# Building the source one-hots of pass 0 two blocks ahead and behind the picks

## What was changed

`hot_sources` is no longer called first in the block for the next block, but after the block's picks, for the block after the next. Its waits for the store of the buffer's former content and for its keys are counted one round further. Two builds stand ahead of the pass instead of one, and the last loop step has none.

```diff
-            def edge_pass(p, extra=None):
+            def edge_pass(p, extra=None, ahead=None):
...
                             if p.kind != "matvec":
                                 pick_block(p, nt, nh, (lambda: item_hots(p, t, h, 1)) if building else None)
+                        if ahead and not final:
+                            ahead(t, h, False)
                         m = msg[h]
...
             def hot_sources(t, h, first):
 
                 if not first:
-                    dve.wait_ge(k_stored[h], t * 16)
-                dve.wait_ge(k_b[h], t * 16 + 16)
+                    dve.wait_ge(k_stored[h], t * 16 + 16)
+                    dve.wait_ge(k_b[h], t * 16 + 32)
+                else:
+                    dve.wait_ge(k_b[h], 16)
...
             def extra(t, h, first, final):
 
-                if h == 0:
-                    hot_sources(t, 1, first)
-                elif not final:
-                    hot_sources(t + 1, 0, False)
                 if not first:
...
             hot_sources(0, 0, True)
-            edge_pass(PASSES[0], extra)
+            hot_sources(0, 1, True)
+            edge_pass(PASSES[0], extra, hot_sources)
```

## The computation

```
A = edge_emb[edge_type].reshape(-1, 16, 16)
h_src = features[edge_src]
msg = einsum('emh,eh->em', A, h_src)
m = segment_sum(msg, edge_dst, num_segments=3125)
```

## Baseline

| what | value |
|---|---|
| time, median of three runs | 4437.59 us (4425.74 to 4439.22) |
| the profiled execution | 4434.66 us, its span 4432.9 us |
| TensorE matmul busy | 3374.6 us (76% of the span) |
| DVE busy | 2940.5 us (66%) |
| GpSimd busy | 2536.6 us (57%) |
| stretch 290 to 410 us, inside pass 0: PE / DVE / GpSimd busy | 98.91 / 93.17 / 99.00 of 120 us |

### One profiled run, no edit

The page is one execution under the profiler, slowest core; times in us unless marked ns, Lnnn a source line. Parts: engine busy times, 40 slices in busy tenths (PEclk is TensorE's granted clock), DMA queues, the critical chain, the costliest instruction groups (busy, mean ns, idle before and its releaser), DMA issues.

```text
span 4432.9 us, 92238 instructions
## 1 busy us (share of the span) xinstructions
PE 3374.6 (76%) x33723; PEld 2963.6 (67%) x33723; DVE 2940.5 (66%) x4359; ACT 703.5 (16%) x1305; POOL 2536.6 (57%) x2285
## 2 busy tenths in 40 slices
PE   5878877588888578888656777776777778486987
PEld 4777777577777467777545777775777777443554
DVE  5777777698989879899945666663566666332222
ACT  1222222000000000000012333331233333100000
POOL 3888887577777667777636555555655555500000
PEclk9888888599999789999858898886888988797978
DMA  2344343132333133333212222221222222484637
GB/s 82 113 116 118 107 122 102 30 76 75 76 76 76 27 76 78 75 76 76 51 35 62 77 85 79 81 77 33 80 77 77 84 78 75 157 333 175 231 138 299
DMA packets 223334, 438.90 MB, mean 99 GB/s; under 512 B 77434, under 2 KB 156990, under 8 KB 223240
## 3 DMA queue, kind: packets, MB, share of 16 engines
q1 hardware_dynamic: 127813, 413.58, 27.1%
q0 software_dynamic: 73152, 21.24, 5.3%
q10 hardware_dynamic: 22275, 2.77, 0.4%
HBM read 302.34 MB, written 134.90 MB: 99 GB/s over the span
## 4 chain that ended last, share of the span: by engine, by line
PE 37%; DVE 23%; issue 17%; POOL 13%; DMA 7%; DVEq 2%; SPq 1%; ACT 1%; POOLq 0%; ACTq 0%
PE ps L925 17%; POOL rows L658 9%; DVE tmp L1233 6%; PE ps L1108 5%; DVE msg L1258 3%; PE ps L980 3%; POOL ends L683 3%; DVE msg L1265 3%; DMA runs<-folded 3%; DVE hot_src L1568 2%; PE ps L940 2%; PE ps L919 2%; PE ps L970 2%; PE ps L862 2%; DMA rows<-table,slot 1%
## 5 line engine op out<-in xcount | busy, mean ns | idle before, releaser
L658 POOL DMA_INDIRECT rows<-tableR,slot x1156 | 1414.0, 1223 | 856.5 <-DVE slot L1193 375.8
L925 PE MATMUL ps<-x,hot_src 125*128 125x128 bf16 (+1 forms) x17748 | 1547.1, 245 | 0.0
L925 PEld LDWEIGHTS ps<-x,hot_src 125*128 125x128 fp8e4 x17748 | 1397.5, 107 | 6.2
L658 POOL DMA_INDIRECT rows<-table,slot x952 | 913.3, 959 | 378.0 <-issue 293.7
L1209 DVE TENSOR_REDUCE rows<-ps 128x32 f32<-128x288 f32 (+1 forms) x816 | 421.6, 517 | 688.3 <-PE ps L925 676.0
L996 PE MATMUL ps<-wn,attr 97*128 97x256 bf16 x4896 | 633.1, 282 | 177.3 <-DVE prod L1258 157.6
L919 PE MATMUL ps<-away,code 128*128 128x144 bf16 x1972 | 497.5, 252 | 229.4 <-DVE hot_src L1568 125.4
L996 PEld LDWEIGHTS ps<-wn,attr 97*128 97x128 bf16 x4896 | 476.2, 101 | 281.9 <-issue 212.0
L1233 DVE TENSOR_TENSOR tmp<-prod,flags 128x1536 bf16<-128x1536 bf16 x240 | 404.9, 1729 | 13.7 <-ACT flags L761 13.7
L919 PEld LDWEIGHTS ps<-away,code 128*128 128x128 fp8e4 x1972 | 222.5, 113 | 258.7 <-issue 245.7
L1108 PE MATMUL ps<-wide,xs 125*48 125x480 bf16 (+2 forms) x1500 | 329.1, 380 | 83.6 <-DVEq L1731 74.2
(11 more groups left out here) (299 smaller groups left out, 3470.3 us busy)
## 6 DMA issues: line engine op xcount, KB each, us to landing
wide<-adj SPq DMA_DIRECT2D x45, 3000.0 KB, 16.3
hot_src<-hots SPq DMA_DIRECT2D x68, 624.0 KB
attr<-hiddens SPq DMA_DIRECT2D x68, 576.0 KB
sums<-flat SPq DMA_DIRECT2D x170, 192.0 KB, 1.9
hot_src<-hots SPq DMA_DIRECT2D x68, 480.0 KB
hots<-hot_src SPq DMA_DIRECT2D x34, 768.0 KB, 3.8
adj<-attr SPq DMA_DIRECT2D x30, 750.0 KB, 3.3
adj<-ends SPq DMA_DIRECT2D x30, 750.0 KB, 3.2
```

Source lines behind the costliest of these rows:

```text
L658: pool.indirect_dma_start(out=rows[h][:, c, 0:p.width], out_offset=None, in_=p.table[:, :], in_offset=bass.IndirectOffsetOnAxis(ap=slot[h] ...
L925: i = nc.tensor.matmul(o[:, c, :, q0:q0 + qn], hot_src[h][0:PN, at:at + P], x3[:, d, j, :, q0:q0 + qn], start=False, stop=(j == 2 and d == ...
```

## Expected

The prediction took GpSimd, full with gathers in pass 0, to bound the block: 5 us gained over 34 blocks with slowing unchanged, put at 8 us with slightly less, so 4437.6 - 8 = 4430 us, range 4398 to 4456 us.

## Measured

Change in run time: -0.92%.

The changed kernel takes 4392.82 us (median of four runs, 4388.9 to 4398.35) against 4435.76 us before (four runs). The ratio is 0.9908, 95% interval 0.9888 to 0.9928: 41 us faster, by the interval 32 to 50 us. That is faster than the predicted range of 4398 to 4456 us.

What follows compares the result with a forecast made beforehand.

Steps and rivals of the forecast that it cites:

- TensorE can then have its first two groups ready, and DVE and TensorE alone would get 0.5 to 1 us faster a block.: Pass 0: build off the block's head, picks ready before DVE asks; without GpSimd a block gains 0.5 to 1 us.
- the waits for the third and fourth group: Pass 0: DVE's waits for later pick groups, said to come from the two pick buffers and to stay.
- GpSimd stops even that; with the slowing unchanged, a block can fall by 0.15 us only.: Pass 0: 69 gathers fill GpSimd's 120 us; only 0.15 us a block can go, 5 us over 34 blocks.
- 8 us for the whole pass: Pass 0: estimated saving with a little less gather slowing beside the moved build, giving 4430 us.
- a branch near the measured time: Pass 0: if the moved build slows gathers 1 us a block less, the time is near 4400 us.

## Review

### Why the prediction was wrong

**The main cause.** The one-hot build stood between DVE and TensorE at the head of the block: TensorE could start its picks only when it ended, and DVE, which reached its picks later, waited 0.38, 1.83 and 1.83 us for them. Behind the picks the build runs while DVE asks TensorE for nothing. TensorE then has two groups ready, DVE frees the pick buffers earlier, and its waits are 1.35 and 1.83 us. Over two blocks the waits of DVE for picks fell from 8.0 to 6.4 us; DVE's busy time fell from 31.96 to 31.55 us, a new wait in front of the build took 0.5 us, the rest are short gaps, and the two blocks went from 40.96 to 39.28 us. That is 0.84 us a block. The 31 middle blocks of the pass gave 22.9 us, the largest part of the 41 us by which the kernel became faster.

**"TensorE can then have its first two groups ready, and DVE and TensorE alone would get 0.5 to 1 us faster a block."** Right: 0.84 us. That the waits for the third and fourth group stay because of the two pick buffers was right for the fourth (1.83 us in both kernels); the third went from 1.83 to 1.35 us and the second, 0.38 us, went away.

**"GpSimd stops even that; with the slowing unchanged, a block can fall by 0.15 us only."** This step failed. It took the mean gather of 1.452 us as a nearly fixed price of DVE's work, wherever in the block that work stands, and so forecast 8 us for the whole pass, which became 33.2 us shorter. In the changed kernel the mean was 1.181 us, and GpSimd waited for slots 12.9 us in 120 us instead of 0.9 us. The slowest gathers did not come from the amount of DVE work but from its sequence: a gather of 4.22 us began just behind the build, while DVE went on to the histogram one-hots and the split without a gap. With one wait of DVE for its own build put between them and nothing moved, that gather took 1.93 us and the mean 1.275 us. The last block of the kernel before, which has no build in front, shows the same one-hots with gathers of 1.04 to 1.36 us:

```profile
757.98 1.04 POOL L658 DMA_INDIRECT rows<-tableR,slot  x1 [0.31 <-issue]
758.12 1.75 DVE L1584 TENSOR_TENSOR attr<-flags,lo_i 128x1536 bf16<-128x1536 bf16 x1
759.33 1.36 POOL L658 DMA_INDIRECT rows<-tableR,slot  x1 [0.30 <-issue]
```

The Trainium skill, page "SBUF — State Buffer", section "SBUF: two separate sides", says that DVE and GpSimd share a pair of SBUF ports, held for one whole instruction, and that certain DVE operations so keep GpSimd from writing the descriptors of its DMAs. The trace agrees that gathers slow down beside the build (1.94 and 2.18 us in the changed kernel against 0.94 us). The gather of 4.22 us, from 351.66 to 355.88 us, outlasted the ends of four DVE operations that followed each other without a gap. These same operations, as closely in sequence but with no build directly in front of them, left gathers at 1.04 to 1.36 us, as the rows above show; what held the one of 4.22 us so long is not shown. For the time it makes no difference: with that gather at 1.93 us the kernel before took 4421.07 us, not clear of the noise from the 4425.86 us with 4.22 us.

The prediction had a branch near the measured time: about 4400 us, if the moved build slowed the gathers 1 us a block less. GpSimd's busy time did fall, from 16.8 to 14.1 us a block. But in that branch GpSimd sets the length of the block, and where GpSimd was relieved and the build left at the head, the steady block did not move. That its time came near was not for its reason.

**Was GpSimd's relief the cause then?** No, but it was needed. With two of the 12 gathers taken from the kernel before, GpSimd had 18.0 us of slack in 120 us and the blocks stayed at 20.45 to 20.51 us; with only DVE's wait put behind the build they stayed at 20.43 and 20.53 us. With two gathers added to the changed kernel, GpSimd had no slack, the blocks took 21.04 us and the kernel was 0.46% slower than before. The condition of the failed step (a GpSimd without slack takes the gain) thus holds, although those gathers cost GpSimd more than the change had freed; what was wrong was that the condition would be met.

**Which half of the change pays?** Neither alone. With TensorE freed from the wait (it picked with the one-hots built a block earlier) and DVE's order left as it was, the kernel was 0.5% slower: in two blocks of four TensorE idled 5.1 us for a free pick buffer, its granted clock was then 0.50 (1.2 GHz), and in the longer of the two DVE waited 2.96 and 4.26 us. With the build two blocks ahead but in front of the picks it was 2.4% slower, with 7.01 us of TensorE idling in a block and 1.8 us of waiting for keys. In the changed kernel TensorE idles too, 1.7 us for the build and 1.63 us for a buffer in one block, but the picks that DVE waits for run at full clock, 0.76 us for nine matmuls and not 1.28 us. The Trainium skill, page "TensorE: Matmul & The Clock Gate", section "HAM oscillation — how this bites in real kernels", tells of the same pattern: waits between bursts put the engine back to its lower clock again and again. The trace of the kernel with TensorE freed agrees, with 0.50 behind the idle of 5.11 us, but 1.00 (2.4 GHz) behind that of 1.68 us. The length of the idle alone does not settle it: in the changed kernel an idle of 1.68 us for the build was followed by half clock, and the idle of 1.63 us for a buffer by full clock. The changed kernel's rows for the first of these (start us, us, instruction, idle before; then a stretch with its granted clock third from the end):

```profile
355.22 0.28 PE L919 MATMUL ps<-away,code 128*128 128x144 bf16 x1 [1.68 <-DVE hot_src L1572]
...
355.20:358.50 3.30, 3.28 (x29) 3.30 (x30) 3.14 (x5) 1.92 (x3) 1.81 (x2) 0.52 0.08 8
```

DVE asks for no picks in that stretch, so half clock costs the block nothing there. Where it falls on the picks that DVE waits for, it does: in the changed kernel's one block of 22.51 us the granted clock was 0.50 from 524.0 to 528.7 us, and DVE waited 1.82 and 4.26 us instead of 1.35 and 1.83. Why the clock fell in that block is not shown.

```profile
528.73 0.61 DVE L1209 TENSOR_REDUCE rows<-ps 128x48 f32<-128x432 f32 x1 [4.26 <-PE ps L925]
```

**A term that the sum left out.** The end of the pass: the last two blocks took 33.5 us before and 24.4 us after, 9.1 us. The forecast counted all 34 blocks as alike. The last two hold one build less, and in the kernel before DVE waited 5.7 us for the last gathers:

```profile
768.73 0.36 DVE L1325 COPY msg<-ps 128x192 f32<-128x192 f32 x1 [5.71 <-DMA rows<-tableR,slot]
```

In the kernel before with two gathers fewer, and in that with DVE's wait behind the build, these two blocks took 31.1 us, so some 2.4 us of the 9.1 us are the relief of GpSimd; the build of three operations took 3.65 us, and the rest was not taken apart.

**What stays outside.** Pass 0 accounts for 33.2 us, inside the 32 to 50 us of the measured interval. The profiled remainder behind pass 0 was 3662.5 us before and 3652.6 us after, and between 3643.5 and 3661.5 us in the five other kernels, which share its code; the 9.9 us between the two traces are within that scatter and are not put down to the change. The 19 later runs of the kernel before had a median of 4425.86 us; the changed kernel's 4392.82 us is 33 us below that, though the two were not timed side by side. So the distance from the predicted range owes something to chance: 4435.76 us less the 33.2 us of pass 0 is 4402.6 us, inside the range of 4398 to 4456 us, though far from its centre of 4430 us.

### What to carry to other kernels

When an operation moves within a loop, price the waits at the places where the other engine is asked, not the wait that the operation itself ends: 3.8 us a block of TensorE's waiting were worth 0.84 us, and taking that wait away without moving the asking made the kernel slower. A mean that contains contention is no constant: before calling an engine full, look at which of its instructions are long and what runs beside them. A run in which the suspected engine gets slack and nothing else changes tells whether it sets the pace.

### What the runs showed of the hardware

One wait of DVE for its own last operation, a gap that cost 1.2 us in six blocks, shortened a neighbouring gather from 4.22 to 1.93 us and turned GpSimd's 0.9 us of slack in 120 us into 11.6 us. And TensorE's clock made blocks of the same work differ: where TensorE did not wait for the build, blocks took 19.60 us with a granted clock of 1.00 on the picks that DVE waited for, and 23.74 us with 0.50; in the changed kernel the one block with 0.50 on these picks took 22.51 us, and the usual block of its kind 19.84 us.
